# Two-layer tower on one core: expert and mixing units in twos, first loads reordered, a shorter gate chain

**Profiler page.** How to read it: one execution, slowest core, us unless ns; L and a number is a source line. 1 busy time by engine, 2 the same in 40 slices (tenths; PEclk the granted TensorE clock), 3 DMA queues, 4 the chain that set the end, 5 groups by cost and what they waited for, 6 DMA issues and landing times.

```text
span 1450.5 us, 17104 instructions
## 1 busy us (share of the span) xinstructions
PE 1233.5 (85%) x6098; PEld 496.1 (34%) x6098; DVE 969.0 (67%) x982; ACT 620.3 (43%) x883; POOL 470.8 (32%) x253
## 2 busy tenths in 40 slices
PE   6957799997995778999798678999889676999986
PEld 2213233235532223333542223332453232333354
DVE  2499865664549996566455899567646599856663
ACT  0263443346335344344625443533551644353365
POOL 3249830013006991002200799000210099700040
PEclk9979999999997999999999799999999889999999
DMA  8334411230003441232001344023200134302310
GB/s 237 118 122 140 161 59 61 88 85 5 15 8 127 157 147 44 71 93 74 2 15 47 116 151 154 15 91 94 54 1 15 61 131 164 111 29 82 89 39 15
DMA packets 58916, 119.40 MB, mean 82 GB/s; under 512 B 9779, under 2 KB 27091, under 8 KB 58323
## 3 DMA queue, kind: packets, MB, share of 16 engines
q1 hardware_dynamic: 58226, 113.99, 24.6%
q10 hardware_dynamic: 608, 4.34, 1.0%
HBM read 113.04 MB, written 5.26 MB: 82 GB/s over the span
## 4 chain that ended last, share of the span: by engine, by line
PE 56%; DVE 13%; POOL 10%; ACT 9%; issue 6%; DMA 4%; SPq 1%; POOLq 0%; DVEq 0%; ACTq 0%
PE ps L713 9%; PE ps L690 8%; PE ps L705 8%; DVE scratch L1239 6%; POOL scratch L492 6%; PE ps L573 4%; PE ps L559 4%; PE ps L642 4%; DVE scratch L1228 3%; PE ps L874 2%; PE ps L620 2%; PE ps L586 2%; DMA scratch<-c_rows 2%; DMA decayT<-in_decayT 2%; ACT work L1002 1%
## 5 line engine op out<-in xcount | busy, mean ns | idle before, releaser
L492 POOL TENSOR_TENSOR scratch<-scratch 128x1024 f32<-128x1024 f32 x124 | 291.5, 2371 | 335.4 <-DVE scratch L1239 335.4
L642 PE MATMUL ps<-scratch,consts 128*128 128x512 f32 x512 | 257.3, 636 | 15.6 <-POOL scratch L492 15.3
L506 POOL TENSOR_TENSOR scratch<-scratch,rmax 128x1024 f32<-128x1024 f32 x32 | 60.9, 1904 | 553.7 <-DVE rmax L1350 549.1
L992 ACT ACTIVATE ps<-steps,vec 128x1024 f32<-128x1024 f32 x128 | 143.0, 1117 | 195.2 <-DVE scratch L1239 193.2
L1239 DVE TENSOR_TENSOR_SCAN scratch<-ps,scratch 128x1024 f32<-128x1024 f32 x100 | 225.5, 2278 | 0.5
L1275 DVE TENSOR_TENSOR scratch<-scratch,ps 128x1024 f32<-128x1024 f32 x108 | 131.9, 1221 | 112.9 <-issue 77.7
L620 PE MATMUL ps<-bc,pick 128*128 128x512 bf16 x256 | 86.2, 422 | 119.6 <-DVE scratch L1228 76.7
L1038 ACT ACTIVATE scratch<-ps 128x1024 f32<-128x1024 f32 x108 | 108.9, 1023 | 163.5 <-PE ps L690 163.5
L642 PEld LDWEIGHTS ps<-scratch,consts 128*128 128x128 f32 x512 | 101.6, 204 | 135.9 <-issue 92.1
L690 PE MATMUL ps<-h_odd,w 64*128 64x512 f32 x512 | 142.4, 643 | 3.8 <-ACT scratch L1038 3.8
L1228 DVE TENSOR_TENSOR scratch<-steps,ps 128x1024 f32<-128x1024 f32 x100 | 122.1, 1221 | 35.1 <-PE ps L620 29.2
(11 more groups left out here) (201 smaller groups left out, 1550.0 us busy)
## 6 DMA issues: line engine op xcount, KB each, us to landing
scratch<-c_rows SPq DMA_DIRECT2D x128, 512.0 KB, 3.7
xc<-gate_rows SPq DMA_DIRECT2D x96, 128.0 KB, 3.0
zs<-gate_rows SPq DMA_DIRECT2D x96, 128.0 KB, 3.0
steps<-routed_table SPq DMA_DIRECT2D x128, 64.5 KB, 1.9
decayT<-in_decayT SPq DMA_DIRECT2D x8, 512.0 KB, 17.2
work<-in_table ACTq DMA_DIRECT2D x1, 2064.0 KB, 14.2
routed_table<-work SPq DMA_DIRECT2D x1, 2064.0 KB, 8.0
w<-in_w ACTq DMA_DIRECT2D x4, 512.0 KB, 21.1
```

The costliest lines, as they stand in the source:

```text
L492: pool.tensor_tensor(hc_slot(k), hs_slot(k), c_slot(k), ALU.mult).then_inc(sem["hc_ready"], 1)
L642: m = mm(ps[:, 6 + c, :], ident, hc_slot(k)[:, c * CH:(c + 1) * CH], start=(n == 0), stop=(n == NS - 1))
L992: act.activation(banks(dA_bank(k)), dt[:, k // NS, :], ACT.Exp, scale=v("A", k % NS))\
```

**Timings so far.**

| what | value |
|---|---|
| median of 3 runs | 1457.11 us |
| the profiled execution, its time | 1452.33 us |
| its span | 1450.5 us |
| mean granted TensorE clock | 0.95 |
| TensorE matmul busy | 1233.5 us (85%), 6098 instructions |
| VectorE busy | 969.0 us (67%) |
| ScalarE busy | 620.3 us (43%) |
| GpSimd busy | 470.8 us (32%) |
| chain that ended last | TensorE 56%, VectorE 13%, GpSimd 10%, ScalarE 9% |

**Computes.**

```python
# token mixing
q = x @ Wq + bq; k = x @ Wk + bk; v = x @ Wv + bv
scores = jnp.einsum('btd,bsd->bts', q, k)
retained = jnp.einsum('bts,bsd->btd', d_gamma_batched * scores, v)
y = retained @ Wo + bo
h = jnp.where(y >= 0, y, prelu_a * y)
...
# expert layer, 16 experts, every expert computed for every token
logits = jnp.einsum('bsd,de->bse', x, gate_w) + gate_b
probs = softmax(logits); top_probs, top_idx = jax.lax.top_k(probs, 2)
top_probs = top_probs / top_probs.sum(-1)
dispatch = sum(one_hot(top_idx) * top_probs)
h1 = jnp.einsum('bsd,edh->bseh', x, w1)
h2 = jnp.einsum('bsd,edh->bseh', x, w2)
hidden = silu(h1) * h2
expert_out = jnp.einsum('bseh,eho->bseo', hidden, w3)
out = jnp.einsum('bseo,bse->bso', expert_out, dispatch)
...
```

**Modification.** It alters five things.

- In the mixing TensorE takes two units of scores and then two units of values, and in the expert layer, from unit 6 on, the order is w1, w2, w2, w1, w3, w3 for two units instead of w1, w2, w3 for each.
- w1 runs 9 units ahead, 7 of them before the gates are turned.
- The gates are picked in a shorter chain: the gate bias is added by a matmul with one row, and the split of the gates into bfloat16 parts is gone. They are turned by two float32 transposes and spread by float32 matmuls of 128 columns; only 4 units instead of 8 get their gates so, the other 28 by broadcast from DRAM. The copies that the turning and the rows need move from ScalarE to one on VectorE.
- The residual copy of h into the accumulators moves from before the first w1 unit to behind w1 units 1 and 2.
- At the start x, the q and k weights and the decay tiles are issued first, seven small loads move to ScalarE's queue, and the table, w1 and w2 are issued only when the last decay tile has landed. The folds of small weights follow the q and k matmuls of the first pair, and the wait for the stored table moves from h to later writers of the same memory.

```diff
-LEAD = 8
+LEAD = 9
+TURN_AT = 7
 TOP_LATE = 1
-GATE_ROWS = 8
+GATE_ROWS = 4
 GATE_RING = 4
+GROUPED = 6
...
         def _(sp):
+            sp.dma_start(xT[:, :], i["x_first"]).then_inc(sem["x_loaded"], 16)
             sp.wait_ge(zeroed, 1)
             for dst, src in [(wq_bd[0:D, 0:D], i["wq"]), (wq_bd[D:P, D:P], i["wq"]),
-                             (wk_bd[0:D, 0:D], i["wk"]), (wk_bd[D:P, D:P], i["wk"]),
-                             (vec[:, :], i["vec"]), (rows[:, :], i["rows"]),
-                             (wvT[:, :], i["wvT"]), (wo_tok[:, :], i["wo_tok"]),
-                             (sel_dt[:, :], i["sel_dt"]), (dt_wT[:, :], i["dt_wT"]), (consts[:, :], i["consts"])]:
-                sp.dma_start(dst, src).then_inc(mix_loaded, 16)
-            sp.dma_start(xT[:, :], i["x_first"]).then_inc(sem["x_loaded"], 16)
-            sp.wait_ge(zeroed, 2)
+                             (wk_bd[0:D, 0:D], i["wk"]), (wk_bd[D:P, D:P], i["wk"])]:
+                sp.dma_start(dst, src).then_inc(qk_loaded, 16)
             for s in range(NT):
                 sp.dma_start(decayT[:, s, :], i["decayT"][:, s, :]).then_inc(decay_loaded[s], 16)
+            sp.wait_ge(zeroed, 2)
...
-                sp.wait_ge(sem["rows_sb"], at(pair, "rows_sb", NC))
-                sp.dma_start(gates_dram, gate_rows).then_inc(sem["gates_stored"], 16)
-                sp.wait_ge(sem["gates_stored"], at(pair, "gates_stored", 16))
+                sp.wait_ge(sem["gatesT_sb"], at(pair, "gatesT_sb", 1))
+                for t in range(HT):
+                    sp.dma_start(gates_dram[:, :, t, :], gatesT[2 * NX * t:2 * NX * (t + 1)])\
+                      .then_inc(sem["gates_stored"], 16)
+                sp.wait_ge(sem["gates_stored"], at(pair, "gates_stored", 16 * HT))
                 for j in range(GATE_ROWS, FFN_UNITS):
                     c, e = divmod(j, NX)
                     if j >= GATE_ROWS + GATE_RING:
                         sp.wait_ge(sem["x_gated"], at(pair, "x_gated", j - GATE_RING + 1))
                     for g in range(2):
                         sp.dma_start(gate_slot(j)[D * g:D * g + D],
-                                     gates_dram[g * NX + e, c * CH:(c + 1) * CH].partition_broadcast(D))\
+                                     gates_dram[g * NX + e, c].rearrange("t k -> (t k)").partition_broadcast(D))\
                           .then_inc(sem[f"gate_loaded{j % GATE_RING}"], 16)
...
-            pe.wait_ge(mix_loaded, 16 * MIX_LOADS)
...
+            def folds():
+                pe.wait_ge(mix_loaded, 16 * MIX_LOADS)
...
+            pe.wait_ge(qk_loaded, 16 * 4)
...
+                if pair == 0:
+                    folds()
...
-                for n in range(UNITS):
+                def values(n):
                     c, s = divmod(n, NT)
-                    if n + 2 < UNITS:
-                        scores(n + 2)
                     pe.wait_ge(sem["masked"], at(pair, "masked", n + 1))
                     pe.wait_ge(sem["vw_sb"], at(pair, "vw_sb", 2))
                     for g in range(2):
...
                         m = mm(ps[half, 4 + c, :], vw[:, s, half], scratch[:, n % 4, g * CH:(g + 1) * CH],
                                start=(s == 0), stop=(s == NT - 1))
                     m.then_inc(sem["retained"], 1)
+                for n in range(0, UNITS, 2):
+                    for k in (n + 2, n + 3):
+                        if k < UNITS:
+                            scores(k)
+                    values(n)
+                    values(n + 1)
...
+                mm(ps[:, 6, 0:2 * NT * NX].rearrange("p (a b) -> p a b", b=NX), v("one")[0:1].to_broadcast([1, P]),
+                   gate_row[0:1].unsqueeze(1).to_broadcast([1, 2 * NT, NX]), start=True, stop=True)
                 for t in range(NT):
                     pe.wait_ge(sem["h_ready"], at(pair, "h_ready", t * P // NCH + 1))
                     m = mm(ps[:, 6, t * 2 * NX:(t + 1) * 2 * NX], h[1][:, t * P:(t + 1) * P], gate_bd[:, :],
-                           start=True, stop=True)
+                           start=False, stop=True, skip_group_check=True)
...
-                    if j in (4, 5):
-                        pe.wait_ge(sem["rows_sb"], at(pair, "rows_sb", j - 3))
-                    for g in range(2):
-                        r = g * NX + e
-                        m = mm(ps[D * g:D * g + D, 6 + j % 2, :], pick[:, r:r + 1].to_broadcast([P, D]),
-                               gatesT[:, c * CH:(c + 1) * CH], start=True, stop=True)
+                    for t in range(HT):
+                        for g in range(2):
+                            r = t * 2 * NX + g * NX + e
+                            m = mm(ps[D * g:D * g + D, 6 + j % 2, t * P:(t + 1) * P], ident[:, r:r + 1].to_broadcast([P, D]),
+                                   gatesT[:, c, :], start=True, stop=True)
                     m.then_inc(sem["gate_ps"], 1)
-                def whole_rows(c):
-                    pe.wait_ge(sem["x_gated"], at(pair, "x_gated", 3 + c))
-                    mm(ps[0:2 * NX, 6 + c, :], pick[:, :], gatesT[:, c * CH:(c + 1) * CH], start=True, stop=True)\
-                        .then_inc(sem["rows_ps"], 1)
...
-                for c in range(NC):
-                    mm(ps[:, 4 + c, :], ident, h[1][:, c * CH:(c + 1) * CH], start=True, stop=True)
-                for j in range(LEAD):
+                for j in range(TURN_AT):
                     first(j)
+                    if j in (1, 2):
+                        mm(ps[:, 3 + j, :], ident, h[1][:, (j - 1) * CH:j * CH], start=True, stop=True)
                 pe.wait_ge(sem["gates_ready"], at(pair, "gates_ready", 1))
-                for t in range(NT):
-                    m = mm(ps[:, 6 + t // 4, (t % 4) * P:(t % 4 + 1) * P],
-                           gates4[:, t].rearrange("p r x -> p (r x)"), ident_bf[:, :], start=True, stop=True)
+                for c in range(NC):
+                    m = pe.transpose(ps[:, 7, c * P:(c + 1) * P],
+                                     gates[:, c * 2 * HT:(c + 1) * 2 * HT, :].rearrange("p g e -> p (g e)"), ident)
                 m.then_inc(sem["gatesT_ps"], 1)
+                first(TURN_AT)
                 pe.wait_ge(sem["gatesT_sb"], at(pair, "gatesT_sb", 1))
                 spread_gate(0)
                 spread_gate(1)
-                for j in range(FFN_UNITS + 1):
-                    if j + LEAD < FFN_UNITS:
-                        first(j + LEAD)
-                    if j < FFN_UNITS:
-                        second(j)
-                    if j == NORM_EARLY:
-                        norm(1, range(NN // NC))
+                for j in range(TURN_AT + 1, LEAD):
+                    first(j)
+                for j in range(GROUPED):
+                    first(j + LEAD)
+                    second(j)
                     if j:
                         expert_out(j - 1)
                     if j + 2 < GATE_ROWS:
                         spread_gate(j + 2)
-                    if j in (1, 2):
-                        whole_rows(j - 1)
-                    if j == ATT_EARLY:
+                for j in range(GROUPED, FFN_UNITS, 2):
+                    if j + LEAD < FFN_UNITS:
+                        first(j + LEAD)
+                    second(j)
+                    second(j + 1)
+                    if j + LEAD + 1 < FFN_UNITS:
+                        first(j + LEAD + 1)
+                    if j == NORM_EARLY:
+                        norm(1, range(NN // NC))
+                    expert_out(j - 1)
+                    expert_out(j)
+                    if j == ATT_EARLY - 1:
                         att_inputs(0)
+                expert_out(FFN_UNITS - 1)
...
+            for dst, src in [(vec[:, :], i["vec"]), (wvT[:, :], i["wvT"]), (wo_tok[:, :], i["wo_tok"]),
+                             (consts[:, :], i["consts"]), (sel_dt[:, :], i["sel_dt"]), (dt_wT[:, :], i["dt_wT"]),
+                             (rows[:, :], i["rows"])]:
+                act.dma_start(dst, src).then_inc(mix_loaded, 16)
             act.wait_ge(mix_loaded, 16 * MIX_LOADS)
-            for dst, src in [(wsT, i["wsT"]), (table, i["table"])]:
-                act.dma_start(dst, src).then_inc(table_loaded, 16)
-            for m, name in enumerate(("w1", "w2")):
-                for a in range(2):
-                    act.dma_start(w12[D * a:D * a + D, m].rearrange("p (a e) h -> p a (e h)", a=2), i[name]).then_inc(w12_loaded, 16)
-            act.wait_ge(fold_ps, 1)
             count, per = [0], ACT_CHAIN
...
+            def fold_copies():
+                act.wait_ge(fold_ps, 1)
...
+            def large_loads():
+                act.wait_ge(decay_loaded[NT - 1], 16)
+                for dst, src in [(wsT, i["wsT"]), (table, i["table"])]:
+                    act.dma_start(dst, src).then_inc(table_loaded, 16)
+                for m, name in enumerate(("w1", "w2")):
+                    for a in range(2):
```

(108 more changed lines are left out.)

**After the run.** Run time went down by 2.2%.

The changed kernel takes 1425.42 us (median of 4 runs, 1423.35 to 1425.49) against 1456.37 us for the kernel before on the same chip (1455.19 to 1458.35): a ratio of 0.9783, 95% interval 0.9766 to 0.9800, or 31.0 us less. Of the profiled executions, before has a span of 1450.5 us and after one of 1423.6 us; the profiled run of before (1452.33 us) lay 4 us under the median of 1456.37 us.

A forecast was written before the change was run, and what follows sets the result against it. TensorE was taken to bound the mixing and expert stage, with the first mixing waiting for decay tiles. Gains of 12.5 + 7 + 15, about 35 us, gave 1422 us, 8 times in 10 between 1404 and 1438.

The forecast's parts named there:

- the start: First loads and first mixing: with the decay tiles alone on the queues, a gain of 12 to 13 us.
- the later mixings: Mixing of the three later pairs: units in twos save 2.4 us in each, 7 us in all.
- the experts: Expert stage: grouped units save 3.2 us with w1 and 0.6 us at the end, 15 us over four pairs.
- the gates: Gate chain before the expert units: gains and losses cancel, within 1.5 us a pair.
- the 0.35 us per two units: Mixing: twos drop two changes of matmul shape per two units, saving about 0.35 us.
- its 0.2 us for each change alone: Mixing: each change of matmul shape costs about 0.2 us, a further unit of scores 0.86 us.
- scores at 16 us and 30 us of mixing: First mixing: scores from about 16 us, then about 30 us of mixing.
- GpSimd, with the table coming late: Start: GpSimd must first treat the late table, then folds the convolution weights until about 47 us.
- The nine groups of two units: Expert stage, groups that still have w1: a saving of 3.2 us.
- the tail: Last four groups of the expert stage, where VectorE (1.22 + 0.69 us a unit) nearly bounds: a saving of 0.6 us.
- the first w1 units inherit the slow clock: Start of the w1 units: they inherit the stretch with clock 0.57; silu still paces them and the ninth waits for one.
- The VectorE chain: Gate picking: the chain on VectorE shortens by about 3 us.

**Why the prediction was right, and where it missed.**

The prediction said 1422 us, from 12.5 us at the start, 7 us in the later mixings, 15 us in the experts and nothing from the gates. The kernel came out at 1425.4 us, 31.0 us below before, inside the range. The main causes are two, and both are measured. The decay tiles no longer keep the first mixing waiting: with the load order put back alone, the chain showed 26.20 us of decay load and the first convolution moved from 46.65 to 58.43 us. And TensorE changes matmul shape half as often where units go in twos: with single units put back alone, each later mixing went from 33.67 to 36.09 us and each expert stage from 106.15 to 109.05 us, 21 us over four pairs.

- The mixing in twos: 2.4 us in each later pair was said, 2.42 us was measured. A unit of scores costs 1.06 us after a change of shape and 0.86 us behind another of its kind, a unit of values 1.01 and 0.86 us, so a change costs 0.20 us one way and 0.15 us the other. These two make the 0.35 us per two units that the prediction used; its 0.2 us for each change alone would give 0.4. The Trainium skill (TensorEngine Tiling (Array Packing), section Key Properties) says that changing the tiling mode drains the engine; the cost of 0.15 to 0.20 us in the trace fits that, though no run shows the drain itself.
- The start: 12.5 us was said, 13.3 us measured. The 13.3 us are roughly 3.0 us from scores that start sooner, 2.4 us from twos, 4.9 us in which TensorE no longer stands still for decay tiles, and about 2.9 us that the lower clock behind that wait had cost. The 25.33 us of decay load in before's chain of work were thus mostly time in which TensorE had other work, and the prediction had no term for the clock here; its total holds because it counted the new start forward, scores at 16 us and 30 us of mixing (16.61 and 29.97 us measured). One step was wrong: that GpSimd, with the table coming late, would fold the convolution weights only at about 47 us. It had folded them at 40.08 us, and TensorE itself sets the time. The prediction also left open which half of the new load order matters. Either gives most of it: with the tiles issued early and the large loads not held back, the convolution began at 48.83 us (the kernel took 1426.2 us); with the large loads held back alone, at 50.17 us (1428.7 us).
- The experts: 15 us was said, 10.6 us measured. The nine groups of two units in which w1 units are still left were sized rightly: with only the tail ungrouped the stage takes 105.88 us, 3.17 us less than the 109.05 us with no group at all, and 3.2 us was said. The term of the sum that failed is the tail, the last four groups, which have only w2 and w3: a gain of 0.6 us a pair was said, and it is a loss of 0.27 us a pair (106.15 against 105.88 us). The prediction counted VectorE's busy time there, but not that there are only two hidden tiles, the inputs of w3: with two w3 units behind each other and no w1 unit between, VectorE's next product has to wait for its tile, 0.60 and 0.81 us.
- The gates: gains and losses were to cancel, within 1.5 us a pair. They do, with 0.26 us a pair lost: the gate part alone gave an expert stage of 109.05 us against 108.79 us. How the losses and gains divide among its parts was not tested. As the prediction said, the first w1 units inherit the slow clock (3.59 us for the first two, against 1.99 us) and silu holds later ones up, though it is the tenth w1 unit that waits for it, 1.21 us, and not the ninth. The VectorE chain got 3.2 us shorter, about 3 us as said, and had the gates ready 3.8 us before TensorE turned them.
- What the sum left out: stages whose code did not change. In the two profiled runs the attention and feed-forward stages took 6.8 us more and the scans 2.6 us less, with the granted clock as the visible difference (below). That the direct gains add up to 31.1 us and the medians differ by 31.0 us is partly chance: the profiled runs differ by 26.9 us, and no trace shows where the other runs of before spent their 4 us more. The parts do not simply add up either: with single units put back, and the new loads and gate part kept, the kernel took 1452.4 us against 1454.0 us for before, although its first mixing ended 11 us sooner; in its trace the scans and the attention and feed-forward stages took 9.1 us more than in before.

Why the attention stage is longer in most traces with the new gate part is not settled. The gate part alone took 1459.7 us against 1455.8 us (ratio 1.0026, 1.0010 to 1.0043), of which about 1 us lies in the stage it changes; the other 3 us were not isolated. In pairs two and three of its trace that stage took 68.4 us, and 66.7 us in before.

**What to carry to other kernels.**

Where TensorE is full and alternates between two matmul shapes, count the changes of shape: ordering units in twos took 6.7% off one stage and 2.7% off another here, with the same matmuls. Check for each such group what the engines between have to wait for. Here the ring between VectorE and w3 held two tiles throughout: in the groups that still had w1 units twos gained, but in the last four, where VectorE's 1.91 us a unit nearly filled TensorE's 2.07 us, they lost. And before delaying or reordering first loads, look at which one is consumed first; giving that one the queues, by issuing it early or by holding the others, was most of the gain either way, 9.6 and 8.3 of 11.8 us.

**What the runs showed of the hardware.**

The length of stages whose code is the same moves with the granted TensorE clock. The attention and feed-forward stage of pair two, by stretch (length, engines' busy times, then the granted clock), first in the run before:

```profile
670.99:737.65 66.66, 55.71 (x628) 36.18 (x629) 32.92 (x54) 43.48 (x92) 15.23 (x8) 0.95 0.07 17
```

In the changed kernel, the stage and then the stretch around the feed-forward's first matmuls within it:

```profile
648.73:717.52 68.79, 56.50 (x629) 36.50 (x628) 32.92 (x54) 43.31 (x92) 15.22 (x8) 0.93 0.07 17
...
691.00:706.00 15.00, 11.16 (x49) 6.96 (x50) 4.62 (x11) 6.79 (x19) 0.00 (x0) 0.66 0.00 0
```

And in the run with the old load order:

```profile
661.66:726.69 65.03, 52.73 (x630) 34.73 (x629) 32.92 (x54) 43.32 (x92) 15.23 (x8) 1.00 0.08 19
```

VectorE is busy for 32.92 us in all three, yet the stage takes 65.03 us at a granted clock of 1.00, 66.66 us at 0.95 and 68.79 us at 0.93. The load order is not what sets it, as the same stage of that run took 68.2 us in pair one and 68.7 us in pair three. In the changed kernel the clock is at the lower of its two levels (1.2 instead of 2.4 GHz) for part of the stretch from 691 to 706 us, and the timelines show the cost. The feed-forward's first matmuls in the changed kernel and what TensorE did just before:

```profile
692.77 0.49 PE L841 MATMUL ps<-scratch,to_model 128*64 128x128 f32 x4 [2.02 <-DVE scratch L1374]
693.55 2.08 PE L871 MATMUL ps<-h_odd,fiT 64*128 64x512 f32 x4 [0.29 <-DVE h_odd L1165]
```

and in the run with the old load order:

```profile
705.62 0.44 PE L842 MATMUL ps<-scratch,to_model 128*64 128x128 f32 x4 [2.02 <-DVE scratch L1369]
706.41 1.13 PE L872 MATMUL ps<-h_odd,fiT 64*128 64x512 f32 x4 [0.34 <-DVE h_odd L1160]
```

The same matmuls took 2.08 us at the lower level and 1.13 us at the higher. TensorE had waited 2.02 us for VectorE ahead of them in both runs, so that wait by itself does not decide it. In the first mixing, the three traces in which TensorE at one point waited 3.7 to 4.3 us for the product with a decay tile (before, the old load order, the gate part alone) show the lower level right behind that wait, with a granted clock of 0.87 to 0.91 from 20 to 60 us, and the five others, with waits of 0.8 us or none, show 1.00. What sets the clock in the attention stage stays open.

The runs of one kernel scattered too: the kernel before ran from 1449.86 to 1459.98 us on one chip. Of its 13 runs there the five above 1456 us had a mean granted clock of 0.946 to 0.948, and the three below 1453 us one of 0.948 to 0.950. So a difference of 3 us between two single runs of this kernel says little; the stages of the two traces say more.
